# Reordering the last units of a gated feed-forward block: half-row stores, weight sums on VectorE, another order on ScalarE and VectorE

**Profile.** One profiled execution on the slowest core, in us unless ns is written; L12 is line 12 of the kernel. 1 busy time (PEld: TensorE's weight loads), 2 busy tenths in 40 slices (PEclk: granted clock), 3 DMA queues, 4 the chain that ended last, 5 costly groups with the idle time before them and its releaser, 6 DMA issues.

```text
span 402.3 us, 5933 instructions
## 1 busy us (share of the span) xinstructions
PE 393.6 (98%) x1904; PEld 206.3 (51%) x1912; DVE 308.2 (77%) x447; ACT 267.5 (66%) x361; POOL 171.4 (43%) x197
## 2 busy tenths in 40 slices
PE   8999999999999999999999999999998999999996
PEld 6555545454444444444444444443444555656885
DVE  0576578988899984879788875658789978787964
ACT  3885898889767786769788763826458656563400
POOL 0234254658865013313255003377767586760000
PEclk9999999999999999999999999999999999999999
DMA  8999939598500020030019532040500000000005
GB/s 295 414 417 398 392 113 235 139 282 190 158 0 3 0 104 2 0 106 0 1 14 235 112 62 54 30 179 29 183 2 0 0 2 0 2 0 2 2 0 210
DMA packets 42030, 43.91 MB, mean 109 GB/s; under 512 B 30864, under 2 KB 31120, under 8 KB 39952
## 3 DMA queue, kind: packets, MB, share of 16 engines
q1 hardware_dynamic: 42000, 43.53, 34.2%
HBM read 29.89 MB, written 6.29 MB: 90 GB/s over the span
## 4 chain that ended last, share of the span: by engine, by line
PE 70%; DVE 10%; ACT 7%; issue 7%; POOL 2%; DMA 2%; SPq 1%; DVEq 0%; ACTq 0%; POOLq 0%
PE pair L730 16%; PE pair L732 16%; PE pair L847 11%; PE pair L804 11%; PE pair L659 8%; PE pair L634 3%; PE pair L620 3%; DVE sh L1478 2%; DMA xf<-in_wdT 2%; PE pair L645 1%; ACT xf L1109 1%; DVE xf L1463 1%; DVE xf L1473 1%; ACT x_sb L1166 1%; ACT sh L1120 1%
## 5 line engine op out<-in xcount | busy, mean ns | idle before, releaser
L730 PE MATMUL pair<-xb_hi,w_sb 128*128 128x512 f16 x448 | 169.9, 379 | 2.6 <-ACT xf L1136 1.2
L732 PE MATMUL pair<-xb_lo,w_sb 128*128 128x512 f16 x448 | 169.8, 379 | 0.0
L730 PEld LDWEIGHTS pair<-xb_hi,w_sb 128*128 128x128 bf16 x448 | 43.8, 98 | 57.6 <-ACT xf L1158 2.3
L732 PEld LDWEIGHTS pair<-xb_lo,w_sb 128*128 128x128 bf16 x448 | 43.8, 98 | 50.5 <-issue 0.3
L659 PE MATMUL pair<-sh,xt_sb 128*128 128x512 f32 (+2 forms) x160 | 57.4, 508 | 0.0
L804 PE MATMUL pair<-x_sb,sh 128*128 128x512 bf16 x248 | 55.3, 379 | 0.8 <-DVE x_sb L1510 0.3
L1109 ACT ACTIVATE xf<-xf,small 128x512 f32<-128x512 f32 x48 | 34.5, 718 | 31.7 <-DVE xf L1463 11.2
L1473 DVE SCALAR_TENSOR_TENSOR xf<-xf,small 128x512 f32<-128x512 f32 x48 | 38.6, 806 | 14.6 <-ACT xf L1109 14.3
L659 PEld LDWEIGHTS pair<-sh,xt_sb 128*128 128x128 f32 x160 | 28.0, 190 | 26.2 <-issue 22.0
L804 PEld LDWEIGHTS pair<-x_sb,sh 128*128 128x128 f16 x256 | 24.7, 98 | 31.4 <-DVE x_sb L1510 1.8
L503 POOL TENSOR_TENSOR w_sb<-w_sb 128x512 bf16<-128x512 bf16 x8 | 9.6, 1196 | 65.1 <-ACT w_sb L981 65.1
(11 more groups left out here) (162 smaller groups left out, 673.5 us busy)
## 6 DMA issues: line engine op xcount, KB each, us to landing
w_sb<-in_wugT SPq DMA_DIRECT2D x8, 1024.0 KB, 10.6
xt_sb<-in_xT SPq DMA_DIRECT2D x16, 256.0 KB, 5.3
x_sb<-in_x SPq DMA_DIRECT2D x4, 1024.0 KB, 9.7
xf<-in_wdT SPq DMA_DIRECT2D x4, 1024.0 KB, 6.5
xt_sb<-in_wdT SPq DMA_DIRECT2D x4, 1024.0 KB, 5.0
out<-x_sb SPq DMA_DIRECT2D x15, 256.0 KB, 2.1
x_dram<-x_sb SPq DMA_DIRECT2D x8, 256.0 KB, 3.3
x_sb<-x_dram SPq DMA_DIRECT2D x2, 1024.0 KB, 5.6
```

The costliest lines, as they stand in the source:

```text
L730: pe.matmul(dst[:, m * 512:(m + 1) * 512], w[:, o:o + P], hi[:, k], start=start and k == 0, stop=False, skip_group_check=not start)
L732: last = pe.matmul(dst[:, m * 512:(m + 1) * 512], w[:, o:o + P], lo[:, k], start=False, stop=k == 1, skip_group_check=not start)
```

**Starting point.**

- time, median of 3: 404.57 us (403.81 to 404.66)
- profiled execution: time, span: 404.2 us, 402.3 us
- TensorE busy in the span: 393.6 us (98%)
- VectorE busy: 308.2 us (77%)
- ScalarE busy: 267.5 us (66%)
- GpSimd busy: 171.4 us (43%)
- granted clock of TensorE, mean: 0.998

**Computes.**

```python
x = x + tanh(g_xattn[0]) * attention(layernorm(x), ctx)
# feed-forward: w_q = clip(round(w / scale), -1, 1) * scale, scale = mean(|w|) + 1e-8
up     = einsum('bsd,ed->bse', layernorm(x), wu)
gate   = einsum('bsd,ed->bse', layernorm(x), wg)
hidden = silu(up) * gate
x = x + tanh(g_ffn[0]) * einsum('bse,de->bsd', hidden, wd)
```

**Patch.** Three things are changed. The rows of the last two batches are stored in 16 half rows, in the order in which the quarters of the output are complete, in place of seven full rows and two halves. The weight sums T1 to T4 are made on VectorE (in units 9 and 10 for the first group, 13 and 14 for the second), no longer on GpSimd. On ScalarE and VectorE the order of some operations is another: in units 8 to 10 the rounding of S3 comes behind the silu of half 22; in unit 11 the remainders of S1 and S2 and the rounding of S3 are placed elsewhere; in unit 12 the copy of the sum of products 1 and 6 (`copy_u2`) comes first, and in units 13 and 14 S3 comes behind the silu of 22.

```diff
 # SyncE
-            for b, t, j in ((2, 0, 3), (2, 1, 3), (2, 2, 3), (2, 3, 3), (3, 0, 4), (3, 1, 4), (3, 2, 4)):
-                sp.wait_ge(s_ef, fin_done(1, j, t))
-                sp.dma_start(out[b, t * P:(t + 1) * P, :], y_tile(b, t)).then_inc(d_out, 16)
-            for c in (1, 0):
-                sp.wait_ge(s_ef, fin_done(1, (4, 7)[c], 3))
-                sp.dma_start(out[3, 3 * P:4 * P, c * 256:(c + 1) * 256], y_tile(3, 3)[:, c * 256:(c + 1) * 256])\
-                    .then_inc(d_out, 16)
-            sp.wait_ge(d_out, 16 * 9)
+            for j in (7, 2, 3, 4):
+                b, c = TARGET[j]
+                for t in range(NT):
+                    sp.wait_ge(s_ef, fin_done(1, j, t))
+                    sp.dma_start(out[2 + b, t * P:(t + 1) * P, c * 256:(c + 1) * 256], fin_rows(j, t)).then_inc(d_out, 16)
+            sp.wait_ge(d_out, 16 * 4 * NT)
 # GpSimd: weights_1 and weights_2 go, with their calls at n == G0, G0 + 1, G1, G1 + 1
 # ScalarE, units 8 to 10 (G0 is 8, G1 is 12)
-                if n >= G0:
-                    act.wait_ge(s_tda, 3)
-                    high_s(n, "S3")
-                elif n >= 3:
+                if 3 <= n < G0:
                     high_h(n, "12")
...
                 silu(n, "22")
+                if n >= G0:
+                    act.wait_ge(s_tda, 3)
+                    high_s(n, "S3")
                 copy_1(n + 1)
 # ScalarE, unit 11
             silu(n, "22")
-            high_s(n, "S3")
+            shift(2, 0)
+            shift(3, 0)
             high_h(n, "22")
             silu(n, "21")
             copy_1(n + 1)
+            high_s(n, "S3")
             high_s(n, "S1")
+            copy_5(n + 1)
             high_s(n, "S2")
-            copy_5(n + 1)
             high_h(n, "21")
-            shift(2, 0)
-            silu(n + 1, "11")
             for n in range(G1, NN):
                 t = n - G1
                 if n == G1:
-                    shift(3, 0)
+                    copy_u2(n)
+                    silu(n, "11")
                 else:
...
                 if n == G1:
                     high_s(n - 1, "S4")
-                copy_u2(n)
+                else:
+                    copy_u2(n)
                 high_h(n, "11")
...
+                silu(n, "22")
                 if n < NN - 1:
                     high_s(n, "S3")
-                silu(n, "22")
                 high_h(n, "22")
 # VectorE
+            def weights_1(g):
+                if g == 0:
+                    hold(dve, s_tda, 3)
+                hold(dve, s_p[4], G0 + 1 + g)
+                dve.tensor_tensor(down_t(g, "T1"), down_td(g, 0, 1), down_td(g, 0, 0), ALU.subtract).then_inc(s_tw, 1)
+                dve.tensor_tensor(down_t(g, "T3"), down_td(g, 1, 1), down_td(g, 0, 1), ALU.subtract).then_inc(s_tw, 1)
+
+            def weights_2(g):
+                hold(dve, s_tw, 4 * g + 2)
+                dve.tensor_tensor(down_t(g, "T2"), down_td(g, 1, 1), down_t(g, "T1"), ALU.subtract).then_inc(s_tw, 1)
+                hold(dve, s_tw, 4 * g + 3)
+                dve.tensor_tensor(down_t(g, "T4"), down_td(g, 1, 0), down_t(g, "T2"), ALU.subtract).then_inc(s_tw, 1)
...
                     add_22(n)
+                if n == G0 + 1:
+                    weights_1(0)
+                if n == G0 + 2:
+                    weights_2(0)
                 make_h(n, "22")
 # VectorE, unit 11
             make_h(n - 1, "21")
             make_h(n, "11")
+            low_s(n - 1, "S1")
             add_12(n)
+            add_22(n)
             low_h(n - 1, "21")
-            add_22(n)
             make_h(n, "12")
-            low_s(n - 1, "S1")
+            low_h(n, "11")
+            make_h(n, "22")
             low_s(n - 1, "S2")
-            make_h(n, "22")
-            low_h(n, "11")
             low_h(n, "22")
 # VectorE, units 12 to 14
                     low_s(n - 1, "S2")
+                    if n == G1 + 1:
+                        weights_1(1)
+                    if n == G1 + 2:
+                        weights_2(1)
                     add_11(n)
...
                 if n > G1:
                     final_evict(0, 3, t)
-                make_h(n, "12")
+                    make_h(n, "12")
                 add_22(n)
                 if n == G1:
                     final_evict(0, 3, t)
+                    make_h(n, "12")
                 low_h(n, "11")
```

More of the change, by code:

```diff
@@ L559, in _ @@
             pool.tensor_tensor(xf_half(2, 1), xf_half(2, 1), xf_half(3, 0), ALU.subtract).then_inc(s_t4, 1)
[L561 to L569, removed]
             def h_of(n, c):
@@ L600, in _ @@
                 low_s(n, "S4")
[L601 to L611, removed]
         @block.tensor
```

**Outcome.** The edit hardly moved the run time (-0.44%).

| | before | after |
|---|---|---|
| time, median of 19 runs | 404.62 us (403.51 to 405.40) | 402.87 us (401.55 to 403.63) |
| ratio, 95% interval | | 0.9956 (0.9945 to 0.9966) |
| profiled execution: time, span | 404.2, 402.3 us | 403.05, 401.3 us |
| end of the last accumulation (VectorE) | 398.85 us | 399.09 us |
| from there to the end of the span | 3.45 us | 2.2 us |

The change takes about 1.8 us off, close to the forecast of 403.0 us; but the profile shows that most of it does not come from where the forecast put it. Lines are numbered anew in the changed kernel: `copy_1` is L1113 (L1136 before), the remainders of the sums L1462 (L1483), the remainders of the halves L1457 (L1478), the product with the gate L1452 (L1473).

A forecast was written before the change was run, and what follows sets the result against it. The prediction took TensorE to bound the kernel where the change acts. Its terms, 1.2 + 0.2 + 0.3 = 1.7 us, less a little for a new wait, gave 403.0 us, range 402.1 to 404.5 us.

The forecast's parts named there:

- TensorE bounds the kernel: Where the change acts, TensorE is busy in all of 340 to 360 us and 18.29 of 20 us in 300 to 320.
- The copy of unit 12's first product starts 1.2 us earlier and the 1.23 us gap closes: Unit 12, before product 6: with S2's remainder moved behind, ScalarE's copy starts about 1.2 us earlier, closing TensorE's 1.23 us gap.
- 0.2 us from the other copies of unit 12: 300 to 320 us: copies of products 5 and 6+1, moved forward, return perhaps 0.2 of the remaining 0.48 us idle.
- The weight sums fit beside VectorE's work in units 13 and 14: Second group, units 13 and 14: VectorE, idle some 3.1 us of 20, has room in total; nothing counted.
- the bound of 4.9 us a group: Weight sums on VectorE: four operations of 1024 elements for each group cost up to 4.9 us.
- the bound of 1.21 us for one operation: Weight sums on VectorE: each takes no more than the 1.21 us of an addition of that size.
- The strongest way to a slower time: VectorE, delayed 2.4 us in each of units 13 and 14, holds up TensorE through evictions: 406.5 us; slower 0.11.
- The end gives 0.3 us: Kernel's end: half-row stores let the last issue begin right behind the last accumulation, not near 399.16 us: 0.3 us less.

**Why the sum of the prediction was right and its main step wrong.**

The main cause of the gain, by the traces, is the end of the kernel: the last store lands sooner. With the half-row stores alone the span ended 2.2 us behind the last accumulation instead of 3.45 us, at an unmoved TensorE, and the time fell to 0.9976 (0.9959 to 0.9992) of that before. The new order and the weight sums alone gave 0.9978 (0.9966 to 0.9990), of which the trace shows 0.54 us as earlier matmuls. 1.25 and 0.54 us make the 1.8 us that were measured. The times alone do not tell the two parts apart in size.

- **TensorE bounds the kernel: right.** It is busy 98% of the span before and after, and what the order gained shows as earlier matmuls.
- **The copy of unit 12's first product starts 1.2 us earlier and the 1.23 us gap closes: wrong.** The gap was 1.16 us after the change. The step took the 1.75 us of VectorE's remainder of S2 for a cost that goes with that operation. It went with the place. The operation takes 0.68 us in its new place, and two others of 0.68 and 0.74 us took 1.65 and 1.75 us in the old one, each ending 0.55 us behind a GpSimd operation that was running when it started. With two of GpSimd's operations there cut from 512 to 64 columns the two took 0.79 and 0.80 us, the gap closed, and the kernel took 400.50 us against 402.87 (the trace shows 1.8 us of this as earlier matmuls). The Trainium skill, page "SBUF — State Buffer", sections "Who interferes with whom" and "Summary: rules for kernel authors", states a rule that fits: a VectorE instruction with two inputs in SBUF contends with a GpSimd instruction that reads SBUF, and the second to issue is blocked until the first has finished. The trace agrees: the waiting VectorE operation ends 0.55 us behind GpSimd's whatever the length of that (0.68 to 1.73 us), and an addition with one input in PSUM took its usual 1.21 us at 305.69 us, beside a GpSimd sum of 304.52 to 306.24 us.
- **0.2 us from the other copies of unit 12: gained and given back.** The gap of 0.07 us ahead of product 3 and the one of 0.41 us at 315.4 us closed, but a wait of 0.23 us for an accumulation and one of 0.50 us for the next unit's copy appeared. From 305 to 327 us the gain of TensorE's matmuls on the kernel before goes from 0.48 to 0.38 us: the waits moved.
- **Not foreseen: 0.41 us in units 10 and 11.** Before, the silu of half 22 stood behind the rounding of S3, which waited for GpSimd, and GpSimd was busy with weight sums from 262.34 to 266.99 us; TensorE waited 0.24 us for it later. Putting S3 behind the silu alone, and moving the weight sums alone, each removed that wait. Two small steps of 0.08 us, at 344.1 and 362.4 us, bring TensorE's gain from 0.38 to 0.54 us at the end.
- **The weight sums fit beside VectorE's work in units 13 and 14: right in the whole kernel, not by themselves.** The eight took 0.68 to 1.64 us each, 7.2 us in all, under the bound of 4.9 us a group. Two of them, 1.46 and 1.64 us, were over the bound of 1.21 us for one operation: they too started beside a GpSimd operation and ended 0.55 us behind it. For the first group the prediction counted on slack of TensorE; there was little, TensorE having been busy for 19.7 us of 20 there before the change, but the group held nothing up. Moved alone, the eight bring two waits of 0.23 us, at 344.1 and 362.7 us, which set TensorE back by 0.64 us, and a time of 1.0006 (0.9994 to 1.0019) of that before. The strongest way to a slower time, VectorE holding up TensorE in units 13 and 14, is thus real, but far smaller than the 3.5 us that lay between the forecast of 403.0 and the 406.5 us named for it.
- **The end gives 0.3 us: mis-sized, it was 1.25 us.** The prediction counted only when the last issue could start. That part came as forecast: the last store was issued 0.36 us behind the last accumulation before and 0.03 us after. The rest, 0.93 us, is the time from this issue to its landing, 2.68 us before and 1.75 us after, which the prediction left as it was. In front of the last store were the bytes of full rows, all issued from 393.74 us on, and the DMA engines were busy at nine tenths or more from about 397.6 to 400.7 us. With the seven full rows cut to a quarter of their bytes, at the same number and order of issues, the last two stores landed 1.8 us after their issue in place of 2.7, the span ended 2.2 us behind the last accumulation, and the time was 0.9959 (0.9946 to 0.9972) of that before: the whole gain at the end, without the 16 half rows. The half rows do the same by starting at 389.4 us and spreading the bytes. The last store is a half row of 128 KB before and after; whether the earlier start or the smaller pieces in front of it do more was not tried apart.

So it is luck that the time came out near the forecast value: a term of 1.2 us that did not come stood beside a term that was 0.95 us too small and one of 0.4 us that was left out.

**What to carry to other kernels.**

When the same operation takes 0.7 us in one place and 1.7 us in another, look at what another engine does at that moment before you move it: what stands in its place may pay the same price. At the end of a kernel, count the bytes that are still on their way, not only when the last store is issued; storing pieces as they are complete took 1.25 us off here, where the earlier issue of the last store alone accounts for 0.33 us. And check a forecast step by step, since a right total can hide a gap that is still open.

**What the runs showed of the hardware.**

Those of VectorE's operations with both inputs in SBUF that started beside a running GpSimd operation ended 0.55 us behind it, in all the cases between 296 and 325 us but one, in the kernel before and after (behind GpSimd operations of 1.15 to 1.73 us, and of 0.80 and 0.68 us with GpSimd's two operations cut to 64 columns); the one had started only 0.03 us ahead of GpSimd's end and took its usual 0.68 us. The product of half 21, whose gate lies in PSUM, took 0.73 us beside GpSimd. GpSimd pays too: in the same stretch of both traces its float32 sums of 128x512 took 1.27 us when no such VectorE operation was running at their start, and 1.52 to 1.73 us when one was. A weight sum (bfloat16, 128x1024) took 2.12 to 2.58 us on GpSimd, and 0.68 us on VectorE where GpSimd did not hold it up. The issue of a store of 128 KB took 0.33 us by itself and about 0.6 us for the last two behind full rows.
